# First stage of a linear-attention and ternary-FFN kernel: keys of tiles 0 to 2 ahead of all values, and background jobs once in three tiles

## The chip, the cores and the metric

The program runs on all 8 cores of one Trainium2 chip. Core c takes batch c // 2 and one half (2048 tokens) of its 4096 tokens; the key and value sums need the whole batch, so each core also reads the other half. The cores exchange nothing. The metric is device time in microseconds, that of the slowest core.

## The reference

Only what the kernel must compute, cut down:

```python
xn = layernorm(x)                                  # x: 4 x 4096 x 2048, float32
q, k, v = xn @ Wq.T + bq, xn @ Wk.T + bk, xn @ Wv.T + bv    # 16 query heads, 4 key/value heads of 128
sq, sk = elu(q) + 1, elu(k) + 1
kv    = einsum('bhsd,bhse->bhde', sk, v)           # summed over all 4096 tokens
k_sum = sk.sum(tokens)
attn  = (sq @ kv) / (sq . k_sum + 1e-6)
s     = attn @ Wo.T
h     = relu((xn @ sign(up_weight).T) * up_scale)  # 8192 hidden
g     = silu((h @ sign(down_weight).T) * down_scale * output_scale)
y     = x + s * g
```

## The kernel before

Each engine has its own instruction stream, written out by hand and tied to the others by semaphores; the order in a stream is the order in the source.

**First stage.** It walks over NSUB = 32 tiles of 128 tokens; tiles 0 to 15 (NOWN) are the core's own and stay in the slab `r0`, tiles 16 to 31 pass through the two buffers `xo`. For each tile:

- SyncE loads x (`x_load`, L1193; three buffers, so a load waits until the tile three back is normalized).
- VectorE takes the statistics (`ln_stats`, L536 and L539), ScalarE the reciprocal deviation (`ln_rstd`, L899 and L901), VectorE the shift (`ln_shift`, L546), ScalarE applies both and writes bf16 (`ln_apply`, L907, counted in `xn_s`).
- TensorE transposes the tile into `ps_tr` (L320), VectorE copies it out (`to_features`, L553, counted in `fm_s`).
- TensorE makes the keys in the bank `ps_k` (L351, 16 matmuls, counted in `kps_s`), then the values in `ps_v` (L361, counted in `vps_s`). The keys of a tile wait for `kb_s` of the tile before (bank emptied), the values for `vt_s`.
- VectorE adds the key bias and clips (L605, L607), ScalarE takes the exponential (L939), VectorE joins both (L615, `sk_s`) and adds the value bias (L618, `vt_s`); TensorE adds the tile to the running sums (`kv_sum`, L334 and L336), one tile late.

VectorE's loop runs ahead by three tiles in the statistics: in loop step st it does, in this order, `to_features(st+1)`, `ln_stats(st+3)`, key bias and clip of st, `ln_shift(st+3)`, from st = 16 on one of 16 `x_sum` steps (1 x 2048 bf16 per partition, in place over blocks of x), key join of st, value bias of st. ScalarE's step st is `ln_rstd(st+3)`, exponential of st, `ln_apply(st+3)`, and then what it owes the background jobs.

**Background jobs.** NKV = 6 jobs of the first stage prepare down_weight. Job k: GpSimd loads two halves (`load_job`, L1111, with a cast to bf16), ScalarE takes the signs of either half (`sign_job`, L917), GpSimd makes four differences (`job_sum`, L1120), ScalarE issues the store to `wS` (`job_store`, L922). Raw data and signs have two buffers each, so `sign_job(k, 0)` waits for the store of job k-2. In ScalarE's loop the signs of job k stand in steps 2+2k and 3+2k, its store in step 5+2k. GpSimd's stream is load of job k, then the differences of job k-1.

**Rest.** Forty steps of a Strassen-like product (L437), whose first six steps' weight loads and sums follow the first stage, then the two second products (L492). The change touches nothing there.

**Start.** The weights `wk_cm` and `wv_cm` come in four quarters each, all issued by GpSimd at once; SyncE holds x of tile 1 until quarter 1 of wk is in, tile 2 until quarter 3 is in, tile 3 until quarter 1 of wv is in, and tile 4 until quarter 3 of wv is in.

Of the kernel before, what the change touches and what calls it, by code (L numbers as in the profile page):

```python
# [11 lines left out]
ALU = mybir.AluOpType  # L12

B, S, DM, H, KVH, DH = 4, 4096, 2048, 16, 4, 8192
KD = KVH * 128
# [4 lines left out]
NSUB = S // 128  # L20
NOWN = T // 128
# [6 lines left out]
NJ = NU  # L28
NKV = 6
J0 = 9  # L30
SLOT = [g % 2 if g < NQ else (g - NQ) % 3 for g in range(NPAIR)]
LOADS = [sum(1 for k in range(g + 1) if SLOT[k] == SLOT[g]) for g in range(NPAIR)]

# [24 lines left out]
def build():  # L58
# [25 lines left out]
    with ExitStack() as top:  # L84
# [38 lines left out]
        wvb = part(r1, 60, 16 * KB, BF16)  # L123
# [87 lines left out]
        xn_s = sem("xn_s")  # L211
# [64 lines left out]
        def xn_dst(st):  # L276
# [3 lines left out]
                return half.rearrange("p (d t) -> p d t", d=DC)[:, :, k * 128:(k + 1) * 128]  # L280
            return xo[st % 2].rearrange("p (d t) -> p d t", d=DC)

        def attn_dst(n):
            g, r = n // 8, n % 8
            tile = [a11[g % 2], hst("a22"), hst("a12"), hst("a21")][r // 2]
            return tile[:, (r % 2) * 512:(r % 2 + 1) * 512]
# [25 lines left out]
        def tensor_program(e):  # L312
            def transposes(st):
                e.wait_ge(xn_s, st + 1)
                if st == 0:
                    e.wait_ge(ident_s, 2)
                if st >= 2:
                    e.wait_ge(fm_s, st - 1)
                for dc in range(DC):
                    mm = e.transpose(ps_tr[st % 2][:, dc * 128:(dc + 1) * 128],  # L320
                                     xn_tm[st % 3][:, dc * 128:(dc + 1) * 128], ident[:])
                mm.then_inc(tr_s, 1)

            def kv_sum(st):
                p = st % 2
                e.wait_ge(sk_s, st + 1)
                e.wait_ge(vt_s, st + 1)
                if st == 0:
                    e.wait_ge(ones_s, 4)
                for kh in range(KVH):  # L330
                    first = st == 0 and kh == 0
                    final = st == NSUB - 1 and kh == KVH - 1
                    cols = slice(kh * 128, (kh + 1) * 128)
                    e.matmul(ps_kv[:, cols], sk_t[p][:, cols], v_t[p][:, cols],  # L334
                             start=first, stop=final, skip_group_check=True)
                    mm = e.matmul(ps_ks[:, kh:kh + 1], sk_t[p][:, cols], ones_b[:, 0:1],  # L336
                                  start=first, stop=final, skip_group_check=True)
                mm.then_inc(kv_s, 1)

            transposes(0)  # L340
            for st in range(NSUB):
                if 1 <= st < NSUB - 1:
                    transposes(st + 1)
                xd = xn_dst(st)
                e.wait_ge(fm_s, st + 1)
                if st >= 1:
                    e.wait_ge(kb_s, st)
                for dc in range(DC):
                    if st == 0 and dc % 4 == 0:
                        e.wait_ge(wk_in[dc // 4], 16)  # L350
                    mm = e.matmul(ps_k[:, :], xd[:, dc, :], wkb[:, dc * KD:(dc + 1) * KD],  # L351
                                  start=(dc == 0), stop=(dc == DC - 1))
                mm.then_inc(kps_s, 1)
                if st == 0:
                    transposes(1)
                if st >= 1:
                    e.wait_ge(vt_s, st)
                for dc in range(DC):
                    if st == 0 and dc % 4 == 0:
                        e.wait_ge(wv_in[dc // 4], 16)  # L360
                    mm = e.matmul(ps_v[:, :], xd[:, dc, :], wvb[:, dc * KD:(dc + 1) * KD],  # L361
                                  start=(dc == 0), stop=(dc == DC - 1))
                mm.then_inc(vps_s, 1)
                if st >= 1:
                    kv_sum(st - 1)

            def product_ready(g, p):
                if p == "p1":
# [159 lines left out]
        def vector_program(e):  # L528
# [12 lines left out]
            def ln_shift(st):  # L541
                sl = st % 4
                e.wait_ge(rstd_s, st + 1)
                if st >= 4:
                    e.wait_ge(xn_s, st - 3)
                e.scalar_tensor_tensor(negmr[sl][:], mv[sl][:, 0:1], -1.0, rstd[sl][:],  # L546
                                       ALU.mult, ALU.mult).then_inc(negmr_s, 1)
# [6 lines left out]
                    "p (d t) -> p d t", d=DC)).then_inc(fm_s, 1)  # L554

            def x_sum(k):
                quarter, which = k // 4, k % 4
                cols = slice(quarter * 2048, (quarter + 1) * 2048)

                def q(name):  # L560
                    return x_block(name)[:, cols]

                if k == 0:
                    e.wait_ge(vps_s, NOWN)
                    e.wait_ge(fm_s, NOWN)
                else:
                    e.wait_ge(xs_s, k)
                if k == 2:
                    e.wait_ge(jsg_s, 2 * NKV)
                elif k == 3:  # L570
                    for i in range(2):
                        e.wait_ge(j_out[i], 16 * (NKV // 2))
                if which == 0:
                    op = e.tensor_tensor(q("t3"), q("b22"), q("b12"), ALU.subtract)
                elif which == 1:
                    op = e.tensor_tensor(q("t1"), q("b12"), q("b11"), ALU.subtract)
                elif which == 2:
                    op = e.tensor_tensor(q("t2"), q("b22"), q("t1"), ALU.subtract)
                else:
                    op = e.tensor_tensor(q("t4"), q("b21"), q("t2"), ALU.subtract)  # L580
                op.then_inc(xs_s, 1)
# [2 lines left out]
            e.memset(ceps5[:], 1e-5).then_inc(ones_s, 1)  # L584
            e.memset(ceps6[:], 1e-6).then_inc(ones_s, 1)
            e.memset(cneg1[:], -1.0).then_inc(ones_s, 1)
            ln_stats(0)
            ln_shift(0)
            to_features(0)
            for st in range(1, 3):  # L590
                ln_stats(st)
                ln_shift(st)
            for st in range(NSUB):
                p = st % 2
                if st + 1 < NSUB:
                    to_features(st + 1)
                if st + 3 < NSUB:
                    ln_stats(st + 3)
                e.wait_ge(kps_s, st + 1)
                if st == 0:  # L600
                    e.wait_ge(smalls_in, 16 * 5)
                    e.tensor_scalar(bq1[:], bq_t[:], 1.0, None, ALU.add).then_inc(bq1_s, 1)
                if st >= 2:
                    e.wait_ge(sk_s, st - 1)
                e.tensor_tensor(kb[p], ps_k[:, :], bk_bc, ALU.add).then_inc(kb_s, 1)  # L605
                e.wait_ge(kb_s, st + 1)
                e.tensor_scalar_min(ke[p], kb[p], 0.0).then_inc(kneg_s, 1)  # L607
                if st + 3 < NSUB:
                    ln_shift(st + 3)
                if st >= NOWN:  # L610
                    x_sum(st - NOWN)
                e.wait_ge(ke_s, st + 1)
                if st >= 2:
                    e.wait_ge(kv_s, st - 1)
                e.scalar_tensor_tensor(sk_t[p], kb[p], 0.0, ke[p],  # L615
                                       ALU.max, ALU.add).then_inc(sk_s, 1)
                e.wait_ge(vps_s, st + 1)
                e.tensor_tensor(v_t[p], ps_v[:, :], bv_bc, ALU.add).then_inc(vt_s, 1)  # L618

            def w_sums(g):  # L620
                if g < NQ:
# [271 lines left out]
        def scalar_program(e):  # L893
# [35 lines left out]
            e.dma_start(bv_bc, bv_d[0:1, :].broadcast_to([128, KD])).then_inc(smalls_in, 16)  # L929
            e.wait_ge(ones_s, 4)  # L930
            e.activation(ke[0][:, 0:1], ceps5[:], AF.Ln).then_inc(warm_s, 1)
            for st in range(3):
                ln_rstd(st)
                ln_apply(st)
            for st in range(NSUB):
                if st + 3 < NSUB:
                    ln_rstd(st + 3)
                e.wait_ge(kneg_s, st + 1)
                e.activation(ke[st % 2], ke[st % 2], AF.Exp).then_inc(ke_s, 1)  # L939
                if st + 3 < NSUB:  # L940
                    ln_apply(st + 3)
                if 5 <= st < 5 + 2 * NKV and st % 2:
                    job_store((st - 5) // 2)
                if 2 <= st < 2 + 2 * NKV:
                    sign_job((st - 2) // 2, st % 2)

            def copy_s1(g):
                e.wait_ge(p_s["p1"], g + 1)
# [120 lines left out]
        def gpsimd_program(e):  # L1069
# [29 lines left out]

            def load_job(k):  # L1100
                if k < NKV:
                    e.wait_ge(xn_s, 3 + 2 * k)
                    if k >= 2:
                        e.wait_ge(jsg_s, 2 * (k - 1))
                elif k == NKV:
                    e.wait_ge(vps_s, NSUB)
                else:
                    e.wait_ge(jsg_s, 2 * k)
                for half in range(2):
                    cols = slice(half * 2048, (half + 1) * 2048)  # L1110
                    e.dma_start(job_raw(k, half), dn_pre[k, :, cols]).then_inc(j_in[k % 2], 16)  # L1111
# [280 lines left out]
```

## Time and profile before

| | us |
|---|---|
| median of the 2 runs shown | 2407.71 |
| the 2 runs | 2303.54 and 2511.89 |
| the profiled execution's own time | 2302.65 |
| its span, slowest core (core 4) | 2300.8 |
| spans of the 8 cores | 2282.7 to 2300.8 |
| TensorE busy | 2232.2 (97%) |
| VectorE, ScalarE, GpSimd busy | 1067.8 (46%), 710.8 (31%), 503.3 (22%) |

The profile is one execution, read on the core that ended last; the other cores can be read too. "Idle before" in a row is the time in which the engine had nothing to run, and the name behind the arrow is what ended it. All times inside a core count from its first instruction. The span leaves out 1.85 us of the time (2302.65 - 2300.8).

### The profile page before, as it was taken

The numbers are of one execution on the slowest core, as the hardware profiler recorded it, in microseconds if no ns is written. First come the engines' busy times: TensorE is split into PE (matmuls) and PEld (weight loads), VectorE is DVE, ScalarE is ACT, GpSimd is POOL, SyncE is SP. The second block draws the span as 40 slices with busy tenths as digits, with TensorE's granted clock in tenths as the row PEclk, the third lists the DMA queues.
The fourth block names the chain that finished last, engine by engine and source line by source line (L and its number), as shares of the span: only waits on it lengthen the run. The fifth ranks groups of instructions, "written<-read, shape, count | busy, mean of one in ns | idle before, by whom it ended". The sixth has DMA issues, their size and how long they took to land.

```text
span 2300.8 us, 29672 instructions; the slowest of 8 cores (2282.7 to 2300.8 us)
## 1 busy us (share of the span) xinstructions
PE 2232.2 (97%) x10738; PEld 1031.8 (45%) x10880; DVE 1067.8 (46%) x1395; ACT 710.8 (31%) x691; POOL 503.3 (22%) x495
## 2 busy tenths in 40 slices
PE   4979999999999999999999989999999999999998
PEld 1535544444444444444444434444444444444443
DVE  3869967776544444444444328710033111244343
ACT  2544326666455555555554310000011000011111
POOL 1341000000153443443441100000023000033333
PEclk7989999999999999999999999999999999999999
DMA  9874324445889899888886792482357242457553
GB/s 199 207 199 161 111 42 103 108 109 115 192 189 206 201 195 217 193 192 214 188 194 160 168 230 82 150 283 103 128 163 227 101 149 80 153 176 250 161 193 134
DMA packets 173327, 381.05 MB, mean 166 GB/s; under 512 B 11776, under 2 KB 120320, under 8 KB 156416
## 3 DMA queue, kind: packets, MB, share of 16 engines
q1 hardware_dynamic: 125248, 241.98, 31.0%
q0 software_dynamic: 32528, 114.31, 28.1%
q10 hardware_dynamic: 15408, 22.85, 2.9%
q8 instruction: 89, 1.46, 0.3%
q14 instruction: 54, 0.44, 0.1%
HBM read 339.26 MB, written 127.93 MB: 203 GB/s over the span
## 4 chain that ended last, share of the span: by engine, by line
PE 90%; DMA 7%; issue 1%; DVE 1%; ACT 0%; POOL 0%; POOLq 0%; DVEq 0%; SPq 0%; ACTq 0%
PE psB L437 17%; PE psA L437 12%; PE psC L437 12%; PE psA L492 10%; PE psB L492 10%; PE psC L492 10%; PE psM L492 5%; PE psN L492 5%; PE ps_v L361 4%; PE ps_k L351 3%; DMA wS<-r 2%; DMA hS<-r 1%; DMA r<-wv_cm 1%; DMA r<-aS 1%; PE ps_tr L320 1%
## 5 line engine op out<-in xcount | busy, mean ns | idle before, releaser
L437 PE MATMUL psB<-r 128*128 128x512 bf16 x1882 | 435.1, 379 | 1.9
L437 PE MATMUL psC<-r 128*128 128x512 bf16 x1253 | 289.7, 379 | 1.4
L437 PE MATMUL psA<-r 128*128 128x512 bf16 x1254 | 289.7, 379 | 1.2
L437 PEld LDWEIGHTS psB<-r 128*128 128x128 bf16 x1920 | 187.8, 98 | 225.6
L1120 POOL TENSOR_TENSOR r<-r 128x1024 fp8e4<-128x1024 fp8e4 x128 | 260.9, 2038 | 86.5 <-ACT r L917 76.1
L492 PE MATMUL psA<-r 128*128 128x512 fp8e4 (+1 forms) x1115 | 254.7, 382 | 7.1 <-DMA r<-aS 6.8
L492 PE MATMUL psB<-r 128*128 128x512 fp8e4 (+1 forms) x1116 | 252.5, 379 | 0.2
L492 PE MATMUL psC<-r 128*128 128x512 fp8e4 (+1 forms) x1116 | 252.5, 379 | 0.2
L1062 ACT ACTIVATE r<-r,os_bc 128x512 f32<-128x512 f32 x64 | 46.1, 722 | 572.7 <-DVE r L816 572.7
L1176 POOL TENSOR_TENSOR r<-r 128x512 f32<-128x512 f32 x64 | 81.4, 1271 | 583.5 <-DVE r L792 579.7
L437 PEld LDWEIGHTS psC<-r 128*128 128x128 bf16 x1280 | 125.2, 98 | 150.6
L437 PEld LDWEIGHTS psA<-r 128*128 128x128 bf16 x1280 | 125.0, 98 | 149.6
L808 DVE TENSOR_TENSOR r<-psA,r 128x512 f32<-128x512 f32 x16 | 11.0, 689 | 358.7 <-PE psA L492 358.7
L492 PEld LDWEIGHTS psA<-r 128*128 128x128 bf16 x1120 | 110.0, 98 | 141.2 <-issue 10.6
L1002 ACT ACTIVATE r<-r,uscb 128x1024 bf16<-128x1024 f32 x96 | 110.1, 1148 | 204.4 <-DVE r L674 192.3
L492 PEld LDWEIGHTS psB<-r 128*128 128x128 bf16 x1120 | 109.7, 98 | 132.0
L492 PEld LDWEIGHTS psC<-r 128*128 128x128 bf16 x1120 | 109.7, 98 | 132.0
L666 DVE TENSOR_TENSOR r<-psB,r 128x1024 f32<-128x1024 f32 x40 | 49.0, 1225 | 197.8 <-PE psB L437 197.8
L361 PE MATMUL ps_v<-r 128*128 128x512 bf16 x510 | 121.2, 391 | 16.7 <-DVE r L618 12.5
L917 ACT ACTIVATE r<-r 128x2048 fp8e4<-128x2048 bf16 x64 | 119.0, 1899 | 41.5 <-DMA wS<-r 41.4
L492 PE MATMUL psM<-r 128*128 128x512 fp8e4 (+1 forms) x558 | 131.5, 379 | 0.1
L492 PE MATMUL psN<-r 128*128 128x512 fp8e4 (+1 forms) x557 | 131.5, 379 | 0.2
(139 smaller groups left out, 2174.7 us busy)
## 6 DMA issues: line engine op xcount, KB each, us to landing
r<-hS SPq DMA_DIRECT2D x56, 1024.0 KB, 6.6
r<-dn_pre POOLq DMA_DIRECT2D x64, 512.0 KB, 8.2
r<-up_pre POOLq DMA_DIRECT2D x64, 512.0 KB, 7.5
hS<-r SPq DMA_DIRECT2D x32, 1024.0 KB, 7.3
r<-wS SPq DMA_DIRECT2D x28, 1024.0 KB, 9.6
wS<-r SPq DMA_DIRECT2D x26, 896.0 KB, 8.8
r<-x_own SPq DMA_DIRECT2D x16, 1024.0 KB, 9.4
r<-x_oth SPq DMA_DIRECT2D x16, 1024.0 KB, 4.9
```

The costliest lines, as they stand in the source:

```text
L320: mm = e.transpose(ps_tr[st % 2][:, dc * 128:(dc + 1) * 128], xn_tm[st % 3][:, dc * 128:(dc + 1) * 128], ident[:])
L351: mm = e.matmul(ps_k[:, :], xd[:, dc, :], wkb[:, dc * KD:(dc + 1) * KD], start=(dc == 0), stop=(dc == DC - 1))
L361: mm = e.matmul(ps_v[:, :], xd[:, dc, :], wvb[:, dc * KD:(dc + 1) * KD], start=(dc == 0), stop=(dc == DC - 1))
L437: mm = e.matmul(CHAIN[p][:, j * 512:(j + 1) * 512], w[:, c * 128:(c + 1) * 128], x[:, c * 1024 + j * 512:c * 1024 + (j + 1) * 512], start= ...
L492: mm = e.matmul(BK[b], hr[h % 4][:, c * 512 + tt * 128:c * 512 + (tt + 1) * 128], w[:, c * 1024 + piece * 512:c * 1024 + (piece + 1) * 512 ...
L666: e.tensor_tensor(c_u2, PB[:, :], c_s1, ALU.add).then_inc(u2_s, 1)
L808: e.tensor_tensor(t_g[n % 8], bank, acc, ALU.add).then_inc(t1_s, 1)
L917: e.activation(job_sign(k, 2 * half, 2), job_raw(k, half), AF.Sign, saturate=False).then_inc(jsg_s, 1)
L1002: op = e.activation(hst(["a11", "a22", "a12", "a21"][k]), CQ[k], AF.Relu, scale=usc[:, f:f + 1])
L1062: e.activation(t_g[n % 8], t_g[n % 8], AF.Silu, scale=os_bc[:]).then_inc(silu_s, 1)
L1120: e.tensor_tensor(jf(k, out), jf(k, one), jf(k, two), ALU.subtract, saturate=False).then_inc(jt_s, 1)
L1176: e.tensor_tensor(t, t, x_ld[k], ALU.add).then_inc(yadd_s, 1)
```

## The change

The order of the first stage's opening is written out anew. TensorE does transposes and keys of tiles 0, 1 and 2, then the values of tiles 0 and 1, the sum of tile 0, transposes of tile 3, values of tile 2, sum of tile 1; from tile 3 on the order is as before. The values of tile 1 go into the bank `ps_k` (`v_bank`). VectorE's and ScalarE's streams are reordered to match; in VectorE's, the statistics of tiles 5 and 6 both stand in step 3, from step 4 on they run three ahead as before. The jobs' steps are set by `JAT` = 5, 8, 11, 14, 17, 20: signs of job k in steps JAT[k] and JAT[k]+1, its store in step JAT[k]+3, its load after `xn_s` reaches JAT[k]+1. As the jobs now end later, the `x_sum` steps are ordered so that the first eight need no memory of the jobs. The number of instructions of each kind is unchanged.

```diff
+JAT = [5 + 3 * k for k in range(NKV)]
+        def v_bank(st):
+            return ps_k if st == 1 else ps_v
...
-            transposes(0)
-            for st in range(NSUB):
-                if 1 <= st < NSUB - 1:
-                    transposes(st + 1)
+            def keys(st):
                 xd = xn_dst(st)
                 e.wait_ge(fm_s, st + 1)
                 if st >= 1:
                     e.wait_ge(kb_s, st)
+                if st == 3:
+                    e.wait_ge(vt_s, 2)
...
+            def values(st):
+                xd = xn_dst(st)
+                if st == 1:
+                    e.wait_ge(kb_s, 3)
+                elif st == 2:
+                    e.wait_ge(vt_s, 1)
+                elif st >= 3:
                     e.wait_ge(vt_s, st)
...
+            for st in range(3):
+                transposes(st)
+                keys(st)
+            values(0)
+            values(1)
+            kv_sum(0)
+            transposes(3)
+            values(2)
+            kv_sum(1)
+            for st in range(3, NSUB):
+                if st + 1 < NSUB:
+                    transposes(st + 1)
+                keys(st)
+                values(st)
+                kv_sum(st - 1)
...
             def x_sum(k):
-                quarter, which = k // 4, k % 4
+                if k < 8:
+                    quarter, which = k // 2, k % 2
+                else:
+                    quarter, which = k % 4, k // 4
...
-                if k == 2:
+                if k == 8:
                     e.wait_ge(jsg_s, 2 * NKV)
-                elif k == 3:
+                elif k == 12:
...
+            ln_stats(0)
+            ln_shift(0)
+            to_features(0)
+            ln_stats(1)
+            ln_shift(1)
+            key_bias(0)
+            to_features(1)
+            key_map(0)
+            ln_stats(2)
+            ln_shift(2)
+            key_bias(1)
+            to_features(2)
+            key_map(1)
+            key_bias(2)
+            ln_stats(3)
+            ln_shift(3)
+            value_bias(0)
+            value_bias(1)
+            key_map(2)
+            to_features(3)
+            ln_stats(4)
+            ln_shift(4)
+            value_bias(2)
+            for st in range(3, NSUB):
+                ahead = st + 2 if st == 3 else st + 3
+                if st + 1 < NSUB:
+                    to_features(st + 1)
+                if ahead < NSUB:
+                    ln_stats(ahead)
+                key_bias(st)
+                if ahead < NSUB:
+                    ln_shift(ahead)
+                if st >= NOWN:
+                    x_sum(st - NOWN)
+                key_map(st)
+                value_bias(st)
+                if st == 3:
+                    ln_stats(6)
+                    ln_shift(6)
...
-                if 5 <= st < 5 + 2 * NKV and st % 2:
-                    job_store((st - 5) // 2)
-                if 2 <= st < 2 + 2 * NKV:
-                    sign_job((st - 2) // 2, st % 2)
+                if st - 3 in JAT:
+                    job_store(JAT.index(st - 3))
+                if st in JAT:
+                    sign_job(JAT.index(st), 0)
+                if st - 1 in JAT:
+                    sign_job(JAT.index(st - 1), 1)
...
-                    e.wait_ge(xn_s, 3 + 2 * k)
+                    e.wait_ge(xn_s, JAT[k] + 1)
```

ScalarE's opening (not shown) is `ln_rstd`/`ln_apply` of tile 0, of tile 1, exponential 0, `ln_rstd`/`ln_apply` of tile 2, exponentials 1 and 2, then tiles 3 and 4; in step 3 it does tiles 5 and 6.

## Rows read from the trace of the kernel before

**Rows 1.** Spans and granted clock by core.

```profile
core 3: 2293.2 us, clock 0.991
core 4: 2300.8 us, clock 0.989
...
core 6: 2286.3 us, clock 0.996
```

**Rows 2.** Waits of TensorE, 0 to 340 us, core 4: total, times, longest.

```profile
PE ps_v L361 <- DVE r L618: 12.5, 1, 12.5
```

**Rows 3.** The same of core 3.

```profile
PE ps_k L351 <- DVE r L605: 5.9, 1, 5.9
```

**Rows 4.** ScalarE, core 4: start, length, instruction, idle before and its releaser.

```profile
154.00 1.91 ACT L917 ACTIVATE r<-r 128x2048 fp8e4<-128x2048 bf16 x1 [16.16 <-DMA wS<-r]
```

**Rows 5.** VectorE of core 4 behind it.

```profile
156.56 0.16 DVE L546 SCALAR_TENSOR_TENSOR negmr<-mv,rstd 128x1 f32<-128x1 f32 x1 [14.75 <-ACT rstd L901]
```

**Rows 6.** TensorE of core 4 behind that.

```profile
158.52 6.46 PE L361 MATMUL ps_v<-r 128*128 128x512 bf16 x16 [12.50 <-DVE r L618]
```

**Rows 7.** The six job stores, issue to landing: core 4, then core 5.

```profile
DMA to landing us min/median/max: 4.7/8.8/26.6
```

```profile
DMA to landing us min/median/max: 4.6/13.6/16.7
```

**Rows 8.** Windows of core 4: engine busy times, granted clock, DMA share, GB/s.

```profile
127.00:154.00 27.00, 18.92 (x123) 9.78 (x123) 14.03 (x22) 7.32 (x7) 9.60 (x6) 0.94 0.94 210
...
200.00:260.00 60.00, 59.63 (x401) 31.86 (x407) 54.37 (x91) 21.95 (x29) 0.00 (x0) 1.00 0.41 140
```

**Rows 9.** Chain of core 4: values of tiles 13 and 30.

```profile
169.65 3.45 PE ps_v L361 x16
...
307.75 3.45 PE ps_v L361 x16
```

**Rows 10.** TensorE of core 4 in the opening.

```profile
36.06 1.86 PE L320 MATMUL ps_tr<-ident,r 128*128 128x128 bf16 x16 [5.98 <-ACT r L907]
...
46.30 1.86 PE L361 MATMUL ps_v<-r 128*128 128x512 bf16 x4 [3.84 <-DMA r<-wv_cm]
...
50.84 5.70 PE L351 MATMUL ps_k<-r 128*128 128x512 bf16 x16 [0.97 <-DVE r L605]
...
69.17 3.62 PE L351 MATMUL ps_k<-r 128*128 128x512 bf16 x15
```

**Rows 11.** VectorE of core 4: statistics of tiles 1, 2 and 3.

```profile
29.94 2.48 DVE L536 BATCH_NORM_STATS2 bn<-r 128x6 f32<-128x512 f32 x4 [13.38 <-DMA r<-x_own]
...
39.44 2.48 DVE L536 BATCH_NORM_STATS2 bn<-r 128x6 f32<-128x512 f32 x4 [5.71 <-DMA r<-x_own]
...
47.18 2.47 DVE L536 BATCH_NORM_STATS2 bn<-r 128x6 f32<-128x512 f32 x4 [2.78 <-DMA r<-x_own]
```

**Rows 12.** Core 6: statistics of tile 2, and keys of tile 3.

```profile
40.10 2.47 DVE L536 BATCH_NORM_STATS2 bn<-r 128x6 f32<-128x512 f32 x4 [6.26 <-DMA r<-x_own]
```

```profile
67.20 3.62 PE L351 MATMUL ps_k<-r 128*128 128x512 bf16 x16
```

**Rows 13.** Keys of tile 2 on core 2, after an idle time.

```profile
59.63 5.30 PE L351 MATMUL ps_k<-r 128*128 128x512 bf16 x15 [1.97 <-DVE r L605]
```

**Rows 14.** VectorE of core 4, one tile of the second half.

```profile
220.13 0.15 DVE L546 SCALAR_TENSOR_TENSOR negmr<-mv,rstd 128x1 f32<-128x1 f32 x1
220.23 1.22 DVE L580 TENSOR_TENSOR r<-r 128x2048 bf16<-128x2048 bf16 x1
...
221.98 0.68 DVE L618 TENSOR_TENSOR r<-ps_v,r 128x512 bf16<-128x512 f32 x1
223.24 1.23 DVE L553 COPY r<-ps_tr 128x2048 bf16<-128x2048 bf16 x1 [0.57 <-PE ps_tr L320]
```

**Rows 15.** Core 4: four differences of one job on GpSimd, and VectorE beside them.

```profile
131.25 8.97 POOL L1120 TENSOR_TENSOR r<-r 128x1024 fp8e4<-128x1024 fp8e4 x4 [5.46 <-ACT r L917]
```

```profile
133.63 1.97 DVE L546 SCALAR_TENSOR_TENSOR negmr<-mv,rstd 128x1 f32<-128x1 f32 x1
```

More of the change, by code:

```diff
@@ L353, in tensor_program @@
                 mm.then_inc(kps_s, 1)
-                if st == 0:
-                    transposes(1)
-                if st >= 1:
+            def values(st):
[5 more added lines that the diff above has]
+                elif st >= 3:
                     e.wait_ge(vt_s, st)
@@ L360, in tensor_program @@
                         e.wait_ge(wv_in[dc // 4], 16)
-                    mm = e.matmul(ps_v[:, :], xd[:, dc, :], wvb[:, dc * KD:(dc + 1) * KD],
+                    mm = e.matmul(v_bank(st)[:, :], xd[:, dc, :],
+                                  wvb[:, dc * KD:(dc + 1) * KD],
                                   start=(dc == 0), stop=(dc == DC - 1))
                 mm.then_inc(vps_s, 1)
-                if st >= 1:
-                    kv_sum(st - 1)
+            for st in range(3):
[13 more added lines that the diff above has]
+                kv_sum(st - 1)
             def product_ready(g, p):
@@ L586, in vector_program, with key_bias @@
             e.memset(cneg1[:], -1.0).then_inc(ones_s, 1)
[L587 to L593, printed above, removed]
+            def key_bias(st):
                 p = st % 2
[L595 to L598, printed above, removed]
                 e.wait_ge(kps_s, st + 1)
@@ L607, in vector_program, with key_map @@
                 e.tensor_scalar_min(ke[p], kb[p], 0.0).then_inc(kneg_s, 1)
[L608 to L611, printed above, removed]
+            def key_map(st):
+                p = st % 2
                 e.wait_ge(ke_s, st + 1)
@@ L616, in vector_program, with value_bias @@
                                        ALU.max, ALU.add).then_inc(sk_s, 1)
+            def value_bias(st):
                 e.wait_ge(vps_s, st + 1)
-                e.tensor_tensor(v_t[p], ps_v[:, :], bv_bc, ALU.add).then_inc(vt_s, 1)
+                e.tensor_tensor(v_t[st % 2], v_bank(st)[:, :], bv_bc, ALU.add).then_inc(vt_s, 1)
+            ln_stats(0)
[37 more added lines that the diff above has]
+                    ln_shift(6)
             def w_sums(g):
@@ L931, in scalar_program, with key_exp @@
             e.activation(ke[0][:, 0:1], ceps5[:], AF.Ln).then_inc(warm_s, 1)
[L932 to L937, printed above, removed]
+            def key_exp(st):
                 e.wait_ge(kneg_s, st + 1)
                 e.activation(ke[st % 2], ke[st % 2], AF.Exp).then_inc(ke_s, 1)
-                if st + 3 < NSUB:
-                    ln_apply(st + 3)
-                if 5 <= st < 5 + 2 * NKV and st % 2:
-                    job_store((st - 5) // 2)
-                if 2 <= st < 2 + 2 * NKV:
-                    sign_job((st - 2) // 2, st % 2)
+            ln_rstd(0)
+            ln_apply(0)
+            ln_rstd(1)
+            ln_apply(1)
+            key_exp(0)
+            ln_rstd(2)
+            ln_apply(2)
+            key_exp(1)
+            key_exp(2)
+            ln_rstd(3)
+            ln_apply(3)
+            ln_rstd(4)
+            ln_apply(4)
+            for st in range(3, NSUB):
+                ahead = st + 2 if st == 3 else st + 3
+                if ahead < NSUB:
+                    ln_rstd(ahead)
+                key_exp(st)
+                if ahead < NSUB:
+                    ln_apply(ahead)
+                if st == 3:
+                    ln_rstd(6)
+                    ln_apply(6)
+                if st - 3 in JAT:
[4 more added lines that the diff above has]
+                    sign_job(JAT.index(st - 1), 1)
             def copy_s1(g):
```

## The prediction

> **What bounds the kernel now.** I read the spans of the cores first, because the time is that of the slowest core. Core 4 ends at 2300.8, core 3 at 2293.2, core 6 at 2286.3 [rows 1]; the other five lie beside core 6. So the question for any edit is what it does to cores 4 and 3, and then how far the rest lets the time fall. TensorE is busy for 97% of the span, so each core is bound by TensorE, and what differs between cores is where TensorE waits. The waits of TensorE in the first stage name it: core 4 waits once for 12.5 us for the value bias of VectorE [rows 2], core 3 once for 5.9 us for a key bias [rows 3].
>
> The wait of core 4 is followed back through the timelines of three engines. TensorE's values of tile 12 start at 158.52 after 12.50 us of idleness [rows 6]. VectorE was held for 14.75 us before a shift, by ScalarE's reciprocal deviation [rows 5], and ScalarE stood for 16.16 us in front of a sign of a background job, until the store of an earlier job had landed at about 154 [rows 4]. That store took 26.6 us from issue to landing; the slowest of core 5 took 16.7 [rows 7]. In the window around it the DMA engines were busy for 94% of the time; later, when only x is loaded, for 41% [rows 8]. So a side job that nobody needs for a millisecond stops the main line through ScalarE's in-order stream.
>
> A check on the price: from the keys of tile 3 to the end, core 6 takes 2286.3 - 67.20 = 2219.1 [rows 1, 12], and core 4 takes 2300.8 - 69.17 = 2231.6 [rows 1, 10]. The difference is 12.5, the wait itself. (The values behind it took 6.46 in place of 3.45 [rows 6, 9], a slower clock, but core 6 has small losses of its own.) The steady period is (307.75 - 169.65) / 17 = 8.12 us a tile [rows 9], all of it TensorE.
>
> **Part one: jobs once in three tiles.** Nothing is added or removed: the same 12 signs, 24 differences, 12 half loads and 6 stores. What moves is ScalarE's wait. Before, the store of job k-2 is issued in step 1+2k and awaited in step 2+2k, one tile or 8.1 us later, against landings with a median of 8.8 on core 4 and 13.6 on core 5 [rows 7]; ScalarE therefore waits in most jobs, and most of that is swallowed by VectorE's lead. After, it is issued in step JAT[k]-3 and awaited in step JAT[k], 3 x 8.12 = 24.4 us later. The load of a job keeps its distance to the sign: it is released three steps ahead of it before and after. The differences begin after the second sign and take 8.97 us [rows 15], a little over one tile, and the store stands two steps behind that sign, so ScalarE doesn't wait for them either.
>
> The DMA load falls too. Taking the loaded window as typical, jobs cost at most (0.94 - 0.41) x 16.25 = 8.6 us of DMA time each [rows 8]; spread over 24.4 us this is 0.35, and the total 0.76. Stores should land in less than the 26.6 of the loaded window. I take the whole 12.5 us of core 4 as gone. What hides the store now is the three tiles; a landing over 24.4 us plus the lead of VectorE (3.85 us, worked out below) would bring the rest back.
>
> The jobs also reach further: their differences end near tile 22 and not near tile 15, still nine tiles before GpSimd must issue the first weight loads of the next stage (after tile 30), so nothing there is late. SyncE's loads are in a queue of their own and are not behind any moved step.
>
> **Part two: keys ahead of values.** The intent is plain: TensorE idles for wv until 46.30 [rows 10], and keys of tiles 1 and 2 could fill that. I follow it on core 4. Tile 1's statistics start at 29.94 and its transposes at 36.06 [rows 10, 11], so 6.1 us go from the start of statistics to transposes. The transposes take 1.86 [rows 10], the copy 1.23 [rows 14], so the keys of tile 1 start at about 39.3 and not at 50.84. They end near 46. Tile 2's statistics can start at 39.44 [rows 11]; behind the key join of tile 0 (about 0.7, by the value bias of the same size [rows 14]) it is 40.0, its transposes start at 46.1, end at 48.0, the copy at 49.3, and the keys of tile 2 run from 49.6 to 53.2. By then wv has been there for seven us. The values of tiles 0 and 1 run to 60.1. At 50.84 TensorE before had K0, V0 and three tiles transposed; after, at 49.6, K0, K1 and the same three. So only 1.2 us of work is ahead, not two tiles' keys.
>
> VectorE gives even that back. Before, it took tile 3's statistics as soon as the data was there, at 47.18 [rows 11]. Now these stand behind the key bias of tile 2, which needs the keys at 53.2: bias and clip take about 1.2, statistics start at 54.4, and tile 3's transposes at 54.4 + 6.1 = 60.5. They end at 61.6, copy to 62.8, statistics of tile 4 start there, and its transposes at 68.9. TensorE has done the values of tile 2 and the sum by 65.5 and waits 3.4 us. Keys of tile 3 then start at 70.0, against 69.17 [rows 10]: 0.8 later. After an idle 1.97 us core 2 took 5.30 for 16 keys where 3.6 is usual [rows 13, 12], so a slow clock adds 1.7, and I add 0.3 for tile 5, whose statistics again come only after the copy of tile 4. The opening then costs what equals a start at 72.0 on core 4.
>
> For core 6, tile 2's statistics begin at 40.10 [rows 12], 0.1 behind core 4's 40.0 in this order: 72.1 for it, against 67.20, as it had lost nothing before. Core 3 loses its wait of 5.9 us, since the key bias of tile 1 no longer stands behind the statistics of tile 4, and pays the same opening.
>
> Cost bounds for what no row shows: the pause before tile 4's transposes costs between 0 (data flow quicker, TensorE back to back: keys of tile 3 near 66.5) and 5.5. The bank `ps_k` for tile 1's values waits for the key bias of tile 2, at about 54, and the values start at 56.7, so it is free. The `x_sum` reordering changes no count; its 16 steps still end in tile 31, and the late steps wait for jobs that ended four tiles earlier: nothing.
>
> **Sum.** The rest of the program from tile 3 on is 2219.1 on core 6, the longest of those without a large wait. Core 6: 72.1 + 2219.1 = 2291.2. Core 4: 72.0 + (2231.6 - 12.5) = 2291.1. Core 3 ends 2293.2 - 5.9 plus about 3 for the opening, near 2290. The slowest is 2291.2; with the 1.85 us between span and time of the profiled execution, 2293.0; I say 2292, since the slowest's 1.7 for the clock is the most uncertain. Against the profiled execution's 2302.65 this is -0.5%. The runs shown are 2303.54 and 2511.89; their median 2407.71 is only the middle of two far apart, the profiled execution stands with the lower, and the forecast is made against it.
>
> **Rivals.**
>
> *The opening pays off* (0.12). VectorE is quicker than I think and TensorE has no pause: keys of tile 3 near 66.5 on every core (what 49.6 plus the work up to there gives without a pause), so 66.5 + 2219.1 + 1.85 = 2287.5, and down to 2284 if job loads that no longer compete in the opening bring x sooner. For it: x of tile 3 is there at 47.18. Against: the statistics are behind the key bias in VectorE's written order, however early the data.
>
> *A stall stays* (0.16). Some core still stands in front of a sign, or the wait moves from the store to the load of a job or of x. For it: landings reach 26.6 [rows 7]. Against: only one landing of core 4 passes 24.4 for sure, its median is 8.8, and the longest of core 5 is 16.7. It would cost up to the 12.5 now lost: 2294 to 2303.
>
> *VectorE becomes the bound in tiles 16 to 23.* The differences of jobs 3, 4 and 5 now fall beside `x_sum`, which they never did. Beside GpSimd's differences a shift of VectorE took 1.97 in place of 0.15 [rows 14, 15]: 1.8 more. VectorE's lead there: its value bias ends at 222.66 [rows 14], TensorE's next values start at 169.65 + 7 x 8.12 = 226.5 [rows 9], so 3.85; its slack is the idle 0.57 a tile [rows 14], 1.7 between jobs. One blocked step a job, 1.8, is hidden by the lead, and this is the forecast, as the trace shows it. Two blocked steps a job, the shift and the `x_sum` behind it, make 3.8: the second and third job each come out 3.8 - 1.7 = 2.1 behind the lead, 4.2 in all, so 2296 (0.08). If each of the four differences blocked a step by 2, a job would cost 8, three jobs 24; less 3.85 and twice 1.7 this leaves 16.8, and 2309, slower than before (0.04). It crosses over at 10.7 + 3.85 + 3.4 = 18 us of blocking, 6 a job. The cost is thus between 0 and 16.8; I take 0, the end that the rows of before are nearest to. Nothing of it can be a gain, as no operation gets shorter.
>
> The Trainium skill, SBUF — State Buffer, section Who interferes with whom, states that a VectorE operation with two SBUF inputs and a GpSimd operation that reads SBUF exclude each other for a whole instruction, and that whichever starts first wins. The shift has two such inputs and its row agrees with it; by that rule `x_sum` is a second candidate, which speaks for 2296, while it may as well win and make GpSimd wait, which costs nothing here.
>
> **How the numbers follow.** Forecast 0.60, the opening that pays off 0.12, a stall that stays 0.16, VectorE as the bound 0.08 and 0.04. The forecast's own range is 2287 to 2297. The range of 2284 to 2303 holds it, the first two rivals and the milder form of the third, and leaves out the harsh form and the tails. A measurement of this kernel can tell about 2% from no change, some 46 us; every case but an unknown one lies inside: faster 0.02, same 0.95, slower 0.03.
>
> **What would show it.** In the profile after: no wait of TensorE over 3 us after 80 us on any core, and no wait of ScalarE's signs for a store; if one is there, part one is wrong. Keys of tile 1 at about 39, keys of tile 2 near 50, a pause of 2 to 4 us ahead of tile 4's transposes released by ScalarE's L907, and keys of tile 3 near 70: if they start at 66 or 67, my reading of VectorE's order is wrong. Shifts of about 2 us beside the differences, up to tile 22, with no wait of TensorE behind. The spans of all cores within 8 us of each other. The prediction is wrong if a core pauses in the later stages, which I take as unchanged.

## The result, and the profile after

The changed kernel is slower: the ratio to the kernel before is 1.0031, 95% interval [1.0018, 1.0045], about 7 us. The medians are 2307.3 us (42 runs) and 2301.55 us (41 runs); some executions of either have one die at a lower clock and take up to 2670 us, and the ratio leaves them out. The profiled execution of the changed kernel took 2304.14 us on the device, 2302.3 on its slowest core. The forecast was 2292, with a range of 2284 to 2303, and the measured time lies above both. The prediction named 2% as the least that can be told from no change; the loss is far below that, but clear of the interval.

| | before | after |
|---|---|---|
| span of the slowest core in the profile | 2300.8 (core 4) | 2302.3 (core 1) |
| spans of the 8 cores | 2282.7 to 2300.8 | 2295.2 to 2302.3 |
| VectorE busy, slowest core | 1067.8 | 1080.1 |
| keys of tile 5 start, median core (slowest) | 85.3 (91.1) | 89.1 (92.0) |
| waits of TensorE for the value bias after that, by core | 0 to 1.6, and 12.5 on core 4 | 5.8 on two, 7.4 or 7.5 on six |
| ScalarE's waits for job stores, by core | 8.0 to 23.9 | none |

The spans of all cores, which answer to [rows 1]:

```profile
core 0: 2297.3 us, clock 0.991
core 1: 2302.3 us, clock 0.991
core 2: 2299.6 us, clock 0.991
core 3: 2300.7 us, clock 0.996
core 4: 2297.4 us, clock 0.992
core 5: 2295.8 us, clock 0.996
core 6: 2295.2 us, clock 0.997
core 7: 2301.8 us, clock 0.991
```

Before, one core stood out, core 3 lay between, and six were early. Now no core stands out, and the fastest is 12.5 us later than the fastest before. The slowest core lost only 1.5 us, but the median core lost 12.5 (2286.0 to 2298.5). A loss common to all cores points to the order of the work, and not to one stalled core. The waits of TensorE on core 1, 0 to 360 us, say where; they answer to [rows 2]:

```profile
PE ps_tr L324 <- ACT r L964: 26.2, 6, 14.8
PE ps_v L369 <- DVE r L635: 7.5, 3, 3.0
PE ps_k L354 <- DMA r<-wk_cm: 6.7, 2, 5.1
PE ps_k L354 <- DVE r L576: 4.8, 3, 1.6
```

L324 are the transposes, L369 the values, L354 the keys, L964 is `ln_apply`, L635 the value bias, L576 `to_features`. Two groups matter: the six waits for `ln_apply` (there were two before), all in the opening, and three for the value bias.

**The store.** The six job stores of core 1, issue to landing, beside [rows 7]:

```profile
DMA to landing us min/median/max: 4.1/4.9/5.8
```

On all eight cores they land in 4.1 to 7.0 us, with medians of 4.2 to 5.7, where the medians before were 8.8 to 13.6, and ScalarE waits for none.

**The opening,** TensorE of core 1: transposes of tiles 3 and 4, keys of 3, transposes and keys of 4 and 5. It answers to [rows 10].

```profile
61.70 1.05 PE L324 MATMUL ps_tr<-ident,r 128*128 128x128 bf16 x16 [0.80 <-ACT r L964]
70.40 1.86 PE L324 MATMUL ps_tr<-ident,r 128*128 128x128 bf16 x16 [3.89 <-ACT r L964]
72.06 5.74 PE L354 MATMUL ps_k<-r 128*128 128x512 bf16 x16
82.16 1.05 PE L324 MATMUL ps_tr<-ident,r 128*128 128x128 bf16 x16 [0.60 <-ACT r L964]
83.05 3.62 PE L354 MATMUL ps_k<-r 128*128 128x512 bf16 x16
90.28 1.05 PE L324 MATMUL ps_tr<-ident,r 128*128 128x128 bf16 x16
91.17 3.62 PE L354 MATMUL ps_k<-r 128*128 128x512 bf16 x16
```

The pause of 3.89 us ahead of tile 4's transposes is there, then a stretch in which matmuls take longer (1.86 for transposes that take 1.05, 5.74 for keys that take 3.62; the granted clock was 0.50 from 70 to 72 us, which is the lower of its two levels, 1.2 GHz of 2.4, and 0.64 on average from 72 to 78), then a small wait for tile 5. From 83.05 on the pace is 8.12 us again, up to the late waits.

**The late jobs.** TensorE of core 1 from 190 to 260 us, its three waits:

```profile
193.72 3.61 PE L369 MATMUL ps_v<-r 128*128 128x512 bf16 x16 [1.45 <-DVE r L635]
...
221.25 3.61 PE L369 MATMUL ps_v<-r 128*128 128x512 bf16 x16 [3.01 <-DVE r L635]
...
248.80 3.61 PE L369 MATMUL ps_v<-r 128*128 128x512 bf16 x16 [3.02 <-DVE r L635]
```

GpSimd's four differences of job 4, and VectorE ahead of the second of these waits; L623 is the clip, L569 the shift, L602 a step of `x_sum`, L630 the key join. They answer to [rows 15] and [rows 14].

```profile
210.65 9.31 POOL L1196 TENSOR_TENSOR r<-r 128x1024 fp8e4<-128x1024 fp8e4 x4 [7.66 <-ACT r L974]
```

```profile
212.97 2.10 DVE L623 TENSOR_SCALAR r<-r 128x512 f32<-128x512 f32 x1
215.00 1.96 DVE L569 SCALAR_TENSOR_TENSOR negmr<-mv,rstd 128x1 f32<-128x1 f32 x1
216.88 1.21 DVE L602 TENSOR_TENSOR r<-r 128x2048 bf16<-128x2048 bf16 x1
218.01 2.49 DVE L630 SCALAR_TENSOR_TENSOR r<-r 128x512 bf16<-128x512 f32 x1
220.43 0.68 DVE L635 TENSOR_TENSOR r<-ps_v,r 128x512 bf16<-128x512 f32 x1
```

Three steps are stretched, the clip by 1.67 (0.43 is usual), the shift by 1.81 (0.15), the join by 1.80 (0.69): 5.3 us a job. The value bias ends at 221.11 and TensorE starts at 221.25. On cores 4 and 5 the waits add up to 5.8 in place of 7.5, but that isn't a smaller loss: the values behind the second wait took 5.30 in place of 3.61 there (granted clock 0.68 on core 4), and the third wait is shorter by the same 1.7. Beside the differences of jobs 0 to 2, which run where there is no `x_sum`, only two steps are stretched, as here at job 1:

```profile
136.73 2.05 DVE L623 TENSOR_SCALAR r<-r 128x512 f32<-128x512 f32 x1
138.70 1.96 DVE L569 SCALAR_TENSOR_TENSOR negmr<-mv,rstd 128x1 f32<-128x1 f32 x1
```

### The profile page after: what moved, and what is told of

Same layout as the page of the kernel before. It is cut to its first block, busy times and chain, and to the rows that moved or that the text cites. A ratio compares the mean times of both kernels' runs of the same rounds, so it can differ in the third digit from the quotient of the medians.

```text
span 2302.3 us, 29815 instructions; the slowest of 8 cores (2295.2 to 2302.3 us)
## 1 busy us (share of the span) xinstructions
PE 2237.4 (97%) x10880; PEld 1031.3 (45%) x10880; DVE 1080.1 (47%) x1395; ACT 712.5 (31%) x691; POOL 503.8 (22%) x495
## 4 chain that ended last, share of the span: by engine, by line
PE 89%; DMA 5%; DVE 3%; issue 1%; ACT 1%; DVEq 0%; POOL 0%; POOLq 0%; SPq 0%; ACTq 0%
PE psB L460 17%; PE psA L460 12%; PE psC L460 11%; PE psA L515 10%; PE psB L515 10%; PE psC L515 10%; PE psM L515 5%; PE psN L515 5%; PE ps_k L354 3%; PE ps_v L369 3%; DMA hS<-r 1%; DMA r<-aS 1%; DMA r<-wk_cm 1%; DVE bn L559 1%; PE ps_tr L324 1%
## 5 line engine op out<-in xcount | busy, mean ns | idle before, releaser
L515 PEld LDWEIGHTS psA<-r 128*128 128x128 bf16 x1120 | 110.0, 98 | 143.5 <-issue 12.5
L1187 POOL DMA_DIRECT2D r<-dn_pre x64 | 35.2, 553 | 470.9 <-ACT r L974 343.9
L354 PE MATMUL ps_k<-r 128*128 128x512 bf16 x512 | 123.5, 396 | 11.4 <-DMA r<-wk_cm 6.7
```

Of the source, the lines that this page charges most:

```text
L515: mm = e.matmul(BK[b], hr[h % 4][:, c * 512 + tt * 128:c * 512 + (tt + 1) * 128], w[:, c * 1024 + piece * 512:c * 1024 + (piece + 1) * 512 ...
```

## The experiments

The theory after these rows: the spacing of the jobs does what it should, and two costs outweigh it, the opening (VectorE's written order) and GpSimd's differences beside `x_sum`. The main rivals: one of the two is the whole loss, or the late waits are a consequence of the opening. "Ratio" is always that to the kernel before, with its 95% interval.

**The opening alone.** Jobs and `x_sum` as before.

```diff
-JAT = [5 + 3 * k for k in range(NKV)]
+JAT = [2 + 2 * k for k in range(NKV)]
...
-                if k < 8:
-                    quarter, which = k // 2, k % 2
-                else:
-                    quarter, which = k % 4, k // 4
+                quarter, which = k // 4, k % 4
...
             ln_apply(4)
+            sign_job(0, 0)
```

> The new opening alone: the jobs keep their old steps (signs of job k in steps 2+2k and 3+2k, store in step 5+2k) and x_sum its old order. Theory: the loss has two parts, the opening (keys of tile 5 start near 91.2 in the changed kernel, and near 85 on a core of the kernel before that had no wait) and the late jobs beside x_sum (7.5 us). Then here only the first is left: keys of tile 5 near 89 to 92 on every core, no wait of TensorE over 1 us after tile 16, ratio to the kernel before 1.000 to 1.004, since a store can still hold ScalarE on some core. Rival one, the late jobs are the whole loss: ratio 0.998 or less. Rival two, the opening is the whole loss: ratio 1.003 with the keys of tile 5 near 91 and nothing else different.

Measured: ratio 1.0031 [1.0008, 1.0054]. Keys of tile 5 start at 85.1 to 90.8, median 87.8, 2.5 later than before; I had expected 89 to 92 on every core, and five are earlier. ScalarE's waits for stores are back (9.4 to 19.2 us by core), and they reach TensorE on every core, with 0.8 us on two cores and 9.6 us on the slowest. Its ScalarE and its TensorE (core 5, two rows):

```profile
154.63 1.91 ACT L971 ACTIVATE r<-r 128x2048 fp8e4<-128x2048 bf16 x1 [10.61 <-DMA wS<-r]
```

```profile
159.15 6.13 PE L369 MATMUL ps_v<-r 128*128 128x512 bf16 x16 [5.06 <-DVE r L632]
```

So the opening loses by itself, and the store's stall isn't an accident of one core and one execution. That the ratio equals that of the whole change doesn't make the opening the whole cause: the time here is made of other waits.

**The jobs alone.** Opening as before, `JAT` and `x_sum`'s order as in the change.

```diff
+JAT = [5 + 3 * k for k in range(NKV)]
...
+                if st - 3 in JAT:
+                    job_store(JAT.index(st - 3))
+                if st in JAT:
+                    sign_job(JAT.index(st), 0)
+                if st - 1 in JAT:
+                    sign_job(JAT.index(st - 1), 1)
...
```

> The new steps of the jobs and the new order of x_sum alone; the opening as before. Theory: no wait of ScalarE for a store, three waits of TensorE for the value bias in tiles 17 to 23, 1.5 + 3.0 + 3.0 us, beside the differences of jobs 3 to 5; the cores end at 2283 to 2293 without the waits, so 2290 to 2300 with them, and the ratio is 0.996 to 1.000. Rival, the opening makes VectorE late and so causes those waits: there are none here and the ratio is 0.995 or less.

Measured: ratio 0.9994 [0.9975, 1.0013]. No wait for a store. Keys of tile 5 start at 81.9 to 86.4, median 83.6. The three waits are there on every core, with no new opening to make VectorE late, so the rival that ties them to the opening falls. Core 1:

```profile
188.27 3.61 PE L362 MATMUL ps_v<-r 128*128 128x512 bf16 x16 [0.80 <-DVE r L622]
215.82 5.30 PE L362 MATMUL ps_v<-r 128*128 128x512 bf16 x16 [3.02 <-DVE r L622]
243.37 3.61 PE L362 MATMUL ps_v<-r 128*128 128x512 bf16 x16 [1.33 <-DVE r L622]
```

They add up to 5.1 or 5.2 us and not to the 7.5 that I expected. The first is 0.80 because the first stretched clip took 1.43 here and 2.06 in the changed kernel; the third is 1.33 because the values behind the second wait took 5.30 in place of 3.61, at a granted clock of 0.69. With that 1.7 the loss of TensorE is 6.8. The run also gives another price for the opening: with the jobs at the same steps, the changed kernel starts the keys of tile 5 at a median of 89.1, which is 5.5 later than here.

**The change without the late differences.** The differences of jobs 3 to 5 work on 8 of their 1024 columns; the rest of them is left out.

```diff
+                n = 8 if 3 <= k < NKV else 1024
-                e.tensor_tensor(jf(k, out), jf(k, one), jf(k, two), ALU.subtract,
-                                saturate=False).then_inc(jt_s, 1)
+                e.tensor_tensor(jf(k, out)[:, :n], jf(k, one)[:, :n], jf(k, two)[:, :n],
+                                ALU.subtract, saturate=False).then_inc(jt_s, 1)
```

> The changed kernel, with the differences of jobs 3, 4 and 5 of the first stage cut from 1024 to 8 columns (so the rest of them is left out of the result); all else as in the changed kernel. Theory: GpSimd's differences block VectorE's clip, shift and key join beside x_sum; without them these take 0.43, 0.15 and 0.69 again, the three waits of TensorE (7.5 us) are gone, and the ratio to the kernel before falls from 1.003 to about 1.000. Rival, x_sum alone is what makes VectorE late there: the waits stay and the ratio stays at 1.003.

Measured: ratio 0.9999 [0.9971, 1.0028]; against the changed kernel that is 0.0032 less, 7.4 us. The waits were 7.5, but the two intervals allow anything from 0 to 14 us, so the time agrees with the price and doesn't measure it; the trace does. No core has a wait for the value bias. The key join from 80 us on, core 1, has no long one left:

```profile
L630 DVE SCALAR_TENSOR_TENSOR r<-r x28: 676/687/694, 89.9 to 305.7; 128x512 bf16<-128x512 f32 x28
```

The opening is as slow as in the changed kernel (tile 5 at 86.7 to 92.3).

**Jobs early, two or three tiles apart.** As the jobs alone, with `JAT = [2, 4, 7, 9, 12, 14]`.

> The kernel before with the jobs' signs in steps 2, 4, 7, 9, 12 and 14 and the one behind, each store three steps later, so that a store is awaited two tiles after its issue in place of one, and every difference ends before the first x_sum but the last job's. Theory: no wait of ScalarE for a store over 2 us, no wait of TensorE after the opening over 1 us, time 2290 to 2295, ratio 0.995 to 0.998. Rival, two tiles are still too short under the heavier DMA load: ScalarE waits for stores and the ratio is 0.999 to 1.001.

Measured: ratio 0.9978 [0.9959, 0.9998]. No wait of TensorE for VectorE after 80 us on any core, though the stores now land in 12 to 20 us (medians by core). ScalarE waits up to 5.8 in total, 4.2 of it at once on core 1 and 2.2 on core 5, where I had expected none over 2. Two cores, 3 and 7, are late in the opening: keys of tile 5 at 90.5 and 91.5, the other six at 84.1 to 85.9. On core 7 the statistics of tile 4 start late, on core 6 they don't:

```profile
61.32 2.47 DVE L537 BATCH_NORM_STATS2 bn<-r 128x6 f32<-128x512 f32 x4 [6.75 <-DMA r<-x_own]
```

```profile
54.53 2.47 DVE L537 BATCH_NORM_STATS2 bn<-r 128x6 f32<-128x512 f32 x4 [1.63 <-DMA r<-x_own]
```

**Jobs one step later at the start.** The same with `JAT = [3, 5, 8, 10, 12, 14]`.

> The kernel before with the jobs' signs in steps 3, 5, 8, 10, 12 and 14 and the one behind, stores three steps later. Against the early jobs of the run before (2, 4, 7, 9, 12, 14) the first job's load no longer stands beside x of tile 4 in the opening, and two of the stores are awaited one tile after their issue. Theory (job loads beside x of tile 4 delay the opening of some cores): keys of tile 5 start at 87 or earlier on all cores, against 90.5 and 91.5 on two cores of that run; no wait of TensorE after it over 1 us unless a store lands late; ratio 0.996 to 0.999. Rival, the opening's spread comes from the weights alone: one or two cores again near 91.

Measured: ratio 0.9985 [0.9973, 0.9997]. Keys of tile 5 start at 81.6 to 86.5 on all cores. No core passes 86.5 in the three runs with the old opening in which the first job's load comes later (this one, the jobs alone, `x_sum` aside); with the early load two of eight do in the run above and one of eight in the kernel before. The traces show the way: between 49 and 68 us VectorE stands waiting for x on six cores in the run above and on seven in the kernel before, and on none of the 24 cores of the three runs with the later load. So the first job's load beside x of tile 4 is what made cores late. But two stores have only one tile again: ScalarE waits up to 13.6 us in total, and core 6 shows 10.9 in one wait and 5.0 on TensorE.

**`x_sum` aside.** The jobs alone, with `x_sum` off the steps that hold differences.

```diff
+XAT = {17: 1, 18: 1, 20: 1, 21: 1, 23: 1, 24: 1, 25: 2, 26: 1, 27: 2, 28: 1, 29: 2, 30: 1, 31: 1}
...
-                if st >= NOWN:
-                    x_sum(st - NOWN)
+                for k in range(XAT.get(st, 0)):
+                    x_sum(sum(XAT.get(i, 0) for i in range(st)) + k)
```

> The opening of before and the jobs of the changed kernel, with no x_sum in steps 16, 19 and 22, where the differences of jobs 3 to 5 run, and two of them in steps 25, 27 and 29. Theory: with x_sum beside them the differences block clip, shift and key join of VectorE, 1.7 + 1.8 + 1.8 = 5.3 us a job, against a lead of 3.85; without it only clip and shift, 3.4 us in a tile that has 1.2 us less to do. The three waits (5.1 us in the run with the jobs alone) are gone and the ratio falls from 0.9994 to 0.995 to 0.998. Rival, the blocking is the same wherever x_sum stands: waits of 1 to 3 us stay in tiles 17 to 23.

Measured: ratio 0.9968 [0.9954, 0.9982]. No wait of TensorE for VectorE after 80 us on any core. The differences still stretch clip and shift, but not the join:

```profile
228.84 1.82 DVE L612 TENSOR_SCALAR r<-r 128x512 f32<-128x512 f32 x1
230.57 1.96 DVE L548 SCALAR_TENSOR_TENSOR negmr<-mv,rstd 128x1 f32<-128x1 f32 x1
```

```profile
L620 DVE SCALAR_TENSOR_TENSOR r<-r x28: 677/685/694, 83.9 to 302.1; 128x512 bf16<-128x512 f32 x28
```

So it is both together that costs. Against the jobs alone the placing of 16 short steps is worth 0.0026, some 6 us; the two intervals allow 1 to 11.

**Statistics ahead in the opening.** The changed kernel with another order for VectorE (and ScalarE's exponential of tile 2 behind tile 3's normalizing).

```diff
             key_map(1)
-            key_bias(2)
             ln_stats(3)
             ln_shift(3)
+            key_bias(2)
             value_bias(0)
+            ln_stats(4)
+            ln_shift(4)
             value_bias(1)
             key_map(2)
             to_features(3)
-            ln_stats(4)
-            ln_shift(4)
             value_bias(2)
```

> The changed kernel with VectorE's statistics of tile 3 ahead of the key bias of tile 2 and those of tile 4 ahead of the value bias of tile 1; ScalarE's exponential of tile 2 behind the normalizing of tile 3. Theory: the pause before the transposes of tile 4 (3.9 us) is VectorE's order, not data; it goes, with the slow clock behind it; keys of tile 5 start near 85 to 87 in place of 87 to 92, and the time falls by 3 to 4 us: ratio 1.000 to 1.002. The three late waits stay. Rival, x of tile 4 or tile 5 isn't there: the pause stays and is released by a load.

Measured: ratio 0.9995 [0.9984, 1.0007], 0.0036 below the change, 8 us (4 to 12 by the intervals): twice what I expected. Keys of tile 5 start at 80.4 to 84.3, median 81.9, 7.2 us earlier than in the change and 3.4 earlier than before. Half of the 3.4 belongs to the later load of the first job: the old opening with that load stands at medians of 83.6 and 83.7. The pause is gone and the clock doesn't fall (granted clock 1.00 from 56 to 100 us on every core). TensorE, core 1: values of tile 2, transposes of tile 4, keys and values of tile 3, and the transposes of tile 5, where a wait of 0.96 is left:

```profile
58.68 3.62 PE L369 MATMUL ps_v<-r 128*128 128x512 bf16 x16
62.46 1.05 PE L324 MATMUL ps_tr<-ident,r 128*128 128x128 bf16 x16
63.35 3.62 PE L354 MATMUL ps_k<-r 128*128 128x512 bf16 x16
66.80 3.62 PE L369 MATMUL ps_v<-r 128*128 128x512 bf16 x16
71.68 1.05 PE L324 MATMUL ps_tr<-ident,r 128*128 128x128 bf16 x16 [0.96 <-ACT r L964]
```

The late waits stay, 5.4 to 7.2 us.

**Both repairs.** Statistics ahead and `x_sum` aside, on the changed kernel.

> Both repairs on the changed kernel: statistics of tiles 3 and 4 ahead, and no x_sum beside differences. Theory: opening 3 to 4 us shorter and 7.5 us of waits gone: 2291 to 2297, ratio 0.995 to 0.998. Rival, the new opening stays longer than the old one even so, then it is no better than the run with the old opening and x_sum aside.

Measured: ratio 0.9964 [0.9950, 0.9978], 8 us faster than the kernel before. Keys of tile 5 start at 80.6 to 84.2, no wait for the value bias on any core. The slowest core:

```profile
core 0: 2286.8 us, clock 0.992
```

Against the run with statistics ahead it is 0.0031 less, 7 us (3 to 11 by the intervals), where the waits were 5.4 to 7.2. Against `x_sum` aside with the old opening (0.9968) it isn't distinguishable.

## Why the prediction was wrong

**What held.** The stall of ScalarE is gone, and with it the one outlying core; the spans lie within 7.1 us of each other, where 8 was forecast. On core 4, for which the opening was worked out, it went as its steps said up to the keys of tile 3: keys of tile 1 were put at 39.3 and came at 39.6, keys of tile 2 at 49.6 and came at 48.8, the pause at 3.4 and came at 3.9, released by `ln_apply` as named, keys of tile 3 at 70.0 and came at 70.8. That the keys ahead of values buy nothing was right for this order of VectorE, whose statistics wait behind the key bias. It isn't so of the keys alone: with statistics ahead the median start of tile 5 is 1.7 us earlier than with the old opening and the same load of the first job, though in the time the two orders can't be told apart (0.9964 and 0.9968).

**The step that failed** is the bound for VectorE beside GpSimd's differences: "I take 0, the end that the rows of before are nearest to". Measured are waits of 7.4 or 7.5 us on six cores and 5.8 on two. The mechanism was on the list as a rival, with two blocked steps a job and 3.8 us. There are three, and 5.3 us. With my own lead of 3.85 the first job gives 5.3 - 3.85 = 1.45, against 1.45 measured; that this agrees to the hundredth is luck, as the same wait was 0.80 in the jobs alone, where the clip took 1.43. Between jobs VectorE's tile takes 7.41 while it catches up (its value biases start at 192.89, 200.30 and 207.71 on core 1), so three tiles win 3 x 0.71 = 2.1, and the next jobs give 5.3 - 2.1 = 3.2 against 3.01 and 3.02. I should have counted which of VectorE's steps can fall beside four differences of 8.97 us in a tile of 8.12: all of them. The row of before showed one, but that was one job of six. On the same core 4 of the kernel before two of the six jobs stretch the clip as well as the shift:

```profile
82.24 1.40 DVE L607 TENSOR_SCALAR r<-r 128x512 f32<-128x512 f32 x1
83.56 1.96 DVE L546 SCALAR_TENSOR_TENSOR negmr<-mv,rstd 128x1 f32<-128x1 f32 x1
...
179.10 1.47 DVE L607 TENSOR_SCALAR r<-r 128x512 f32<-128x512 f32 x1
180.49 1.96 DVE L546 SCALAR_TENSOR_TENSOR negmr<-mv,rstd 128x1 f32<-128x1 f32 x1
```

So "One blocked step a job, 1.8, is hidden by the lead" went by one job where the trace had six. One row of a pattern is a phase, not a bound. The Trainium skill, SBUF — State Buffer, section Who interferes with whom, lists the conditions: two SBUF inputs, which the shift and the key join have, or `tensor_scalar` in a two-port mode, as which the clip would count. By that rule the candidates were four, as `x_sum` too has two SBUF inputs. The trace shows three of them stretched, clip, shift and join, while `x_sum` behind the shift keeps its 1.21; the prediction weighed the rule for the shift and `x_sum` and left out clip and join.

**The opening was sized too low.** My equivalent start was 72.0 on core 4, which is 88.3 for the keys of tile 5; core 4 measured 88.5. But the slowest cores have 91.2 and 92.0. Core 1's statistics of tile 2 started at 41.2, not 40.0, and its slow clock cost 0.8 on the transposes and 2.1 on the keys of tile 3 in place of 1.7 together. I took core 6's tail of 2219.1 for the slowest and not the slowest opening; 2 to 3 us.

**The base was a high one.** The forecast was worked against a profiled execution of 2302.65. Most runs of the kernel before lie between 2293 and 2304 (26 of 41), so 2302.65 is near their top. That suggests that most had less than 12.5 us of stall on their slowest core; only one execution was profiled, so it isn't shown. Of the gain that I booked for the stall, 12.5 on the slowest core, some 7 were to be had against the typical run: `x_sum` aside, which has the jobs' new steps without the waits, is at 0.9968, and the jobs alone, 0.9994, less their 5.2 us of waits are at 0.997. The expected -0.5% was then too much even without the late jobs.

In sum for the span of the slowest core: 2291.2 expected, 7.5 for the late jobs and 2 to 3 for the opening make 2301 to 2302; measured 2302.3.

**Left open.** Why stores land in about 5 us with jobs three tiles apart from tile 5 on, and in 12 to 20 with `[2, 4, 7, 9, 12, 14]`, where the spacing is only a little less: the DMA share of the windows between 100 and 180 us was 0.82 to 1.02 there on core 1, against 0.66 to 0.89 in the changed kernel, and no run changed the load without the order.

## What to carry to other kernels

When work moves later in an in-order kernel, ask what it will stand beside, not only what it leaves: here each job cost VectorE 3.4 us in the first half of the stage, all of it hidden, and 5.3 next to one added step of 1.2 us, which was not. Two engines that block each other need a price for each instruction that can meet, times how many meet, set against the lead; a single stretched row gives the price and not the count. And when TensorE's work is reordered to fill a hole, write VectorE's order first: here a statistic that could run at 47 us and stood behind a bias at 54 cost more (5.5 us at tile 5) than the hole that was to be filled (3.8).

## What the runs showed of the hardware

Beside GpSimd's fp8 subtractions a clip with one SBUF input (128x512 f32, 0.43 us) is stretched to 1.4 to 2.2 us, wherever whole differences run in the runs with jobs three tiles apart, but not in every job of the kernel before; the shift with two inputs goes from 0.15 to 1.96. A bf16 step of `x_sum` behind the shift keeps its 1.21, and the join behind that is stretched from 0.69 to 2.49; without `x_sum` between them the join behind the shift keeps its 0.68. In the changed kernel (core 1) GpSimd's four differences took 9.31 beside `x_sum` and 8.78 without it. The store of 896 KB lands in 4.1 to 7.5 us on every core of every run with jobs three tiles apart, and in 4.0 to 26.6, with medians of 8.8 to 19.5, in the others.
